# Another order for the opening loads, for the rows of the last stage, and another queue for the last store

**Trace summary.** The page is one execution under the profiler, slowest core; times in us unless marked ns, Lnnn a source line. Parts: engine busy times, 40 slices in busy tenths (PEclk is TensorE's granted clock), DMA queues, the critical chain, the costliest instruction groups (busy, mean ns, idle before and its releaser), DMA issues.

```text
span 1849.2 us, 14879 instructions
## 1 busy us (share of the span) xinstructions
PE 1752.8 (95%) x4925; PEld 902.7 (49%) x4925; DVE 1716.4 (93%) x2225; ACT 1686.0 (91%) x1409; POOL 70.4 (4%) x120
## 2 busy tenths in 40 slices
PE   5877999999999999999999999999999999999996
PEld 3433434343444444444444444444444577767774
DVE  6999999999999999999999999999999699999998
ACT  8999999999999999999999999999998477677774
POOL 0000000000000000000000000000000000000000
PEclk8998999999999999999999999999999999999998
DMA  7555777787778886768676766656665899999993
GB/s 310 205 181 219 287 272 294 268 298 255 287 248 309 284 293 243 268 247 288 224 273 203 273 256 244 233 219 230 224 233 205 322 388 404 399 364 393 406 399 149
DMA packets 77741, 513.15 MB, mean 277 GB/s; under 512 B 9312, under 2 KB 10208, under 8 KB 18912
## 3 DMA queue, kind: packets, MB, share of 16 engines
q1 hardware_dynamic: 67104, 481.78, 69.3%
q0 software_dynamic: 10560, 30.42, 5.7%
HBM read 494.34 MB, written 17.83 MB: 277 GB/s over the span
## 4 chain that ended last, share of the span: by engine, by line
ACT 45%; PE 30%; DVE 15%; issue 8%; DMA 2%; SPq 0%; POOL 0%; DVEq 0%; ACTq 0%
ACT wt L412 16%; ACT wt L424 14%; ACT wt L418 14%; PE acc L897 10%; PE acc L924 5%; DVE pair_lo L777 5%; DVE wt L605 3%; PE acc L981 3%; PE acc L979 3%; PE acc L980 3%; PE acc L989 3%; DVE wt L611 2%; DMA pair<-in_adj 2%; PE acc L937 1%; DVE row L850 1%
## 5 line engine op out<-in xcount | busy, mean ns | idle before, releaser
L897 PE MATMUL acc<-wt,msg 128*128 128x512 f32 x2048 | 924.4, 600 | 65.0 <-DVE wt L611 64.9
L897 PEld LDWEIGHTS acc<-wt,msg 128*128 128x128 f32 x2048 | 387.3, 192 | 571.0 <-issue 481.4
L605 DVE SCALAR_TENSOR_TENSOR wt<-pair,wt 128x2048 f32<-128x2048 f32 x256 | 585.5, 2287 | 84.4 <-ACT wt L418 84.0
L611 DVE SCALAR_TENSOR_TENSOR wt<-pair,wt 128x2048 f32<-128x2048 f32 x256 | 584.5, 2284 | 0.0
L412 ACT ACTIVATE wt<-pair 128x2048 f32<-128x2048 f32 x256 | 485.0, 1895 | 11.0 <-DMA pair<-in_adj 9.8
L424 ACT ACTIVATE wt<-wt 128x2048 f32<-128x2048 f32 x256 | 485.1, 1895 | 1.7 <-DVE wt L605 1.7
L418 ACT ACTIVATE wt<-wt 128x2048 f32<-128x2048 f32 x256 | 484.9, 1894 | 0.0
L492 ACT ACTIVATE pair_hi<-pair 128x1024 fp32r<-128x1024 f32 x220 | 224.2, 1052 | 49.4 <-PE acc L981 47.9
L777 DVE TENSOR_TENSOR pair_lo<-pair,pair_hi 128x1024 fp32r<-128x1024 f32 x220 | 258.9, 1216 | 3.1 <-ACT pair_hi L492 1.7
L937 PE MATMUL acc<-other,tan 128*128 128x512 f32 x528 | 237.4, 592 | 0.0
L924 PE MATMUL acc<-pair,tan 128*128 128x512 f32 x456 | 205.0, 592 | 0.0
(11 more groups left out here) (143 smaller groups left out, 649.3 us busy)
## 6 DMA issues: line engine op xcount, KB each, us to landing
pair<-in_adj SPq DMA_DIRECT2D x389, 1024.0 KB, 5.1
other<-in_adj SPq DMA_DIRECT2D x66, 1024.0 KB, 6.9
early_sums<-part POOLq DMA_DIRECT2D x36, 256.0 KB, 4.2
tan<-in_x_cols SPq DMA_DIRECT2D x4, 1024.0 KB, 13.5
x_in<-in_x_cols POOLq DMA_DIRECT2D x16, 256.0 KB, 3.6
x_rows<-row POOLq DMA_DIRECT2D x16, 256.0 KB, 5.6
x_in<-x_rows POOLq DMA_DIRECT2D x16, 256.0 KB, 6.4
part<-early_sums POOLq DMA_DIRECT2D x16, 256.0 KB, 7.2
```

What stands on the lines that cost most here:

```text
L605: v.scalar_tensor_tensor(buf, pair[n % NA][:, :, :], 0.5, buf, ALU.subtract, ALU.mult).then_inc(z_ready, 1)
L611: v.scalar_tensor_tensor(buf, pair[n % NA][:, :, :], 1.0, buf, ALU.is_lt, ALU.mult).then_inc(w_ready, 1)
L897: last = mm(acc0[odd][:, :], msg[:, b, t, :], wt[(i * NB + b) % NX][:, t, :], start=(b == 0 and t == 0), stop=(b == NB - 1 and t == T - 1))
```

**Starting point.**

- time, median of 3 runs: 1851.17 us (1849.61 to 1851.56)
- profiled execution, its own time: 1851.06 us
- its span in the trace: 1849.2 us
- PE busy: 1752.8 us (95%)
- DVE busy: 1716.4 us (93%)
- ACT busy: 1686.0 us (91%)
- chain that ended last: ACT 45%, PE 30%, DVE 15%, issue 8%, DMA 2%

**Computes.**

```python
# x: 8192 x 128, adj: 8192 x 8192, all float32
def layer0(z, dist, W, B):
    msg = z @ W + B
    sens = exp(-(1.0 / dist - 1.0) ** 2 / 0.5)
    return where(dist < 1.0, sens, 0.0) @ msg

def layer1(x, adj, weight, bias):        # hyperbolic graph layer, curvature 1
    h = proj(mobius_matvec(weight, x))
    h = proj(mobius_add(h, proj(expmap0(bias))))
    support = adj @ logmap0(h)           # the tangents of all rows are needed
    xt = relu(logmap0(proj(expmap0(support))))
    return proj(expmap0(xt))

x = layernorm(x + layer0(x, adj, W0, B0))
x = layernorm(x + layer1(x, adj, w1, b1))
```

**Change tried.** x arrives in five pieces instead of four (two of 0.5 MB, then three of 1 MB), and the loads of the opening are issued in another order: the third block of adj comes before the small constants and before the second piece of x, and the last three pieces come between the loads of later blocks. The second stage goes through the rows in the order `ROWS`, which ends with row 8 (10 blocks) instead of row 15 (6 blocks); the blocks in it are the same. Landings are at least 16 slots apart instead of 14, and three of ScalarE's landing stages come one slot later. The last row's output is stored by SyncE's queue; the others stay on GpSimd's.

```diff
--- before.py
+++ after.py
@@ -84,7 +84,9 @@
 OWN = [[n % NB for n, (g, _, _) in JOBS.items() if g is None and n // NB == i] for i in range(NB)]
 LOADED = [n for n, (g, _, _) in JOBS.items() if g is not None]
 
-LATE = [(r, b) for r in range(NB) for b in range(NB) if (r, b) not in EARLY]
+
+ROWS = (0, 1, 2, 3, 4, 7, 6, 5, 13, 9, 15, 11, 12, 10, 14, 8)
+LATE = [(i, b) for i, r in enumerate(ROWS) for b in range(NB) if (r, b) not in EARLY]
 
 
 def accumulator(g):
@@ -121,10 +123,10 @@
 
 
 LAND_VECTOR = (4, 9, 10, 12, 14, 16, 16, 17, 20, 21)
-LAND_SCALAR = (9, 12, 13, 19)
-
-
-LAND_APART = 14
+LAND_SCALAR = (9, 13, 13, 20)
+
+
+LAND_APART = 16
 LAND_FROM = [2 * ROW_ENDS[0]]
 for r in range(1, NB):
     LAND_FROM.append(max(2 * ROW_ENDS[r], LAND_FROM[-1] + LAND_APART))
@@ -132,6 +134,10 @@
 LAND_TENSOR = 2
 assert all(LAND_FROM[r] + LAND_TENSOR <= 2 * ROW_ENDS[r + 1] for r in range(NB - 1))
 SLOTS = LAND_FROM[-1] + max(LAND_VECTOR)
+
+
+X_PIECES = (0, 2, 4, 8, 12, 16)
+X_AHEAD = {4: 2, 6: 3, 8: 4}
 
 PRE_LINKS = 8
 LIFT_LINKS = 26
@@ -201,7 +207,7 @@
 
         small_loaded = sem("small_loaded")
         eye_loaded = sem("eye_loaded")
-        xcol_loaded = [sem(f"xcol_loaded{i}") for i in range(4)]
+        xcol_loaded = [sem(f"xcol_loaded{i}") for i in range(len(X_PIECES) - 1)]
         adj_loaded = [sem(f"adj_loaded{i}") for i in range(NA)]
         other_loaded = [sem(f"other_loaded{i}") for i in range(NO)]
         xin_loaded = sem("xin_loaded")
@@ -209,6 +215,7 @@
         part_loaded = [sem(f"part_loaded{i}") for i in range(2)]
         x1_stored = sem("x1_stored")
         out_stored = sem("out_stored")
+        last_stored = sem("last_stored")
         bias_sq = sem("bias_sq")
         bias_exp = sem("bias_exp")
         hb_ready = sem("hb_ready")
@@ -305,19 +312,21 @@
                 k = (i * NB + b) % NA
                 sp.dma_start(pair[k][:, :, :], adj[i, b]).then_inc(adj_loaded[k], 16)
 
+            def columns(i):
+
+                cols = slice(X_PIECES[i] * BLK, X_PIECES[i + 1] * BLK)
+                sp.dma_start(x_col[:, cols], x_cols[:, cols]).then_inc(xcol_loaded[i], 16)
+
             load(0, 0)
             for dst, src in ((w0_sb, w0), (b0_sb, b0), (b1_sb, b1)):
                 sp.dma_start(dst, src).then_inc(small_loaded, 16)
+            columns(0)
             load(0, 1)
-            for i in range(4):
-                cols = slice(i * N // 4, (i + 1) * N // 4)
-                sp.dma_start(x_col[:, cols], x_cols[:, cols]).then_inc(xcol_loaded[i], 16)
-                if i == 0:
-                    for dst, src in ((w1_sb, w1), (w1c_sb[:, 0:P], w1_cols), (eye_sb[:, :], eye),
-                                     (center_sb[:, :], center)):
-                        sp.dma_start(dst, src).then_inc(eye_loaded, 16)
-                if i < 2:
-                    load(0, i + 2)
+            load(0, 2)
+            for dst, src in ((w1_sb, w1), (w1c_sb[:, 0:P], w1_cols), (eye_sb[:, :], eye), (center_sb[:, :], center)):
+                sp.dma_start(dst, src).then_inc(eye_loaded, 16)
+            columns(1)
+            load(0, 3)
 
             def freed(n):
 
@@ -328,6 +337,8 @@
             for j, n in enumerate(LOADED):
                 before.setdefault(min(n + 2, NB * NB - 1), []).append((j, *JOBS[n][1:]))
             for n in range(4, NB * NB):
+                if n in X_AHEAD:
+                    columns(X_AHEAD[n])
                 for j, r, b in before.get(n, []):
                     if j >= NO:
                         sp.wait_ge(other_done, j - NO + 1)
@@ -341,7 +352,10 @@
                 else:
                     sem_, value = late_count(m - NA)
                     sp.wait_ge(sem_, value)
-                sp.dma_start(pair[(NB * NB + m) % NA][:, :, :], adj[r, b]).then_inc(adj_loaded[(NB * NB + m) % NA], 16)
+                sp.dma_start(pair[(NB * NB + m) % NA][:, :, :], adj[ROWS[r], b]).then_inc(adj_loaded[(NB * NB + m) % NA], 16)
+            sp.wait_ge(y_ready, NB)
+            sp.dma_start(out_blocks[ROWS[NB - 1]], row[:, :, :]).then_inc(last_stored, 16)
+            sp.wait_ge(last_stored, 16)
 
 
         @block.gpsimd
@@ -374,11 +388,11 @@
                     f += 1
                 if n % NB == 5:
                     store_x1(n // NB - 1)
-            pool.dma_start(x_in[:, :, :], x1_dram[0]).then_inc(y_xin_loaded, 16)
+            pool.dma_start(x_in[:, :, :], x1_dram[ROWS[0]]).then_inc(y_xin_loaded, 16)
             pool.wait_ge(part_stored, len(FLUSHES) * 16)
 
             def load_sums(i):
-                pool.dma_start(part[:, i % 2, :], part_dram[i]).then_inc(part_loaded[i % 2], 16)
+                pool.dma_start(part[:, i % 2, :], part_dram[ROWS[i]]).then_inc(part_loaded[i % 2], 16)
 
             load_sums(0)
             load_sums(1)
@@ -388,10 +402,11 @@
                     load_sums(i + 2)
                 if i + 1 < NB:
                     pool.wait_ge(y_sum_ready, i + 1)
-                    pool.dma_start(x_in[:, :, :], x1_dram[i + 1]).then_inc(y_xin_loaded, 16)
-                pool.wait_ge(y_ready, i + 1)
-                pool.dma_start(out_blocks[i], row[:, :, :]).then_inc(out_stored, 16)
-            pool.wait_ge(out_stored, NB * 16)
+                    pool.dma_start(x_in[:, :, :], x1_dram[ROWS[i + 1]]).then_inc(y_xin_loaded, 16)
+                if i + 1 < NB:
+                    pool.wait_ge(y_ready, i + 1)
+                    pool.dma_start(out_blocks[ROWS[i]], row[:, :, :]).then_inc(out_stored, 16)
+            pool.wait_ge(out_stored, (NB - 1) * 16)
 
 
         @block.scalar
@@ -879,8 +894,8 @@
 
             def messages(b):
 
-                if b % 4 == 0:
-                    pe.wait_ge(xcol_loaded[b // 4], 16)
+                if b in X_PIECES:
+                    pe.wait_ge(xcol_loaded[X_PIECES.index(b)], 16)
                 if b >= 2:
                     pe.wait_ge(msg_ready, b - 1)
                 for t in range(T):
```

**Effect.** The edit hardly moved the run time (-0.39%).

The changed kernel took 1843.49 us (median of 6 runs, 1843.09 to 1844.06), the kernel before it 1850.64 us (median of 6 runs, 1849.53 to 1851.56): 7.15 us less, a ratio of 0.9961 (95% interval 0.9949 to 0.9973). The profiled execution took 1843.09 us, its span is 1841.3 us.

The account below looks back on a forecast made before the run. ScalarE was taken to bound the first stage, TensorE the second (DMA full too). Savings of 3.5 + 0.5 + 1 + 0.5 = 5.5 us gave 1845.7 us, 8 times in 10 between 1843.0 and 1848.8 us.

Parts of the forecast that it names:

- The opening: Start of the first stage: ScalarE's waits on the third and fifth block of adj shrink or vanish, saving 3.5 us.
- The products of the second stage: Second stage, TensorE full: the same 133 blocks are multiplied, so another order of rows saves little, 0.5 us.
- The end: Last row's landing: with ten blocks there, the landing before is nearly over and the last waits for matmuls alone, saving 1 us.
- The store: Last row's store at the kernel's end: issued over SyncE's queue it takes 0.5 us less, an estimate.
- The way to the slower side: Second stage, rows 5 and 13 together: landings crowd VectorE, TensorE waits for low parts, 1854 us; chance of slower 0.04.

**Why the prediction was right, and where it was not.**

The forecast was 1845.7 us, 5.5 us less than before; measured were 1843.49 us, 7.15 us less, near the lower end of the forecast range (1843.0 us). The main cause is the opening: with its loads alone reordered the kernel took 1847.11 us instead of 1850.73, 3.6 of the 7.15 us. The last store alone on SyncE's queue gave 1.8 us. The new order of rows and the new landing tables together, without the rest, gave 1.6 us, with an interval that just holds zero. The three add up to 7.0 us. A landing is the chain of VectorE and ScalarE passes that finishes a row after its last product; the tables place its stages in slots of half a block.

**The opening, forecast 3.5 us: right.** The reasoning was that ScalarE bounds the first stage (busy 1263.96 of 1270 us from 100 to 1370 us after the change as well), that its waits on the third and the fifth block of adj are waits behind bytes queued ahead of them, and that TensorE would follow. Alone the change of the loads gave 3.6 us. In the changed kernel the third block was taken up 2.28 us earlier, with the loads alone changed 1.47 us earlier (1.6 to 2.2 were forecast). Its wait of 3.07 us fell to 0.65 us in the changed kernel, and the 1.51 us at the fifth disappeared although ScalarE was there 3.88 us earlier. The second needed its own cause: with the third block early but the last three pieces of x again ahead of the fifth, ScalarE waited 3.63 us there, took it up at 27.46 us (27.42 before the change), and the kernel lost 4.5 us, the whole gain. A wait that is removed early is worth only what the next load on the same queue lets through; moving 2 MB from ahead of the fifth block to behind it is what made the gain real. By itself that move, which was not run, could have given 1.5 us at most, an estimate from the wait of 1.51 us.

**The products of the second stage, forecast 0.5 us less: the step that failed.** The prediction held that TensorE is busy 40 of 40 us there, so that the order saves little inside. That was read from one window (1720 to 1760 us); in two stretches ahead of it TensorE stood idle for 2.0 us (1600 to 1640 us) and 1.67 us (1640 to 1680 us), waiting for VectorE: 2.6 us for low parts of split blocks and 0.9 us for the first pass of a landing. They lie in row 7 and at the start of row 8, where the landings of rows 5 and 6 ran, late behind the short rows 4 and 5 (6 and 4 blocks). First product to last took 392.5 us before and 389.8 after, 2.7 us less, and three profiles of each kind agree on it within 0.03 us. What did it is the spacing of the landings, not the order of the rows: with the landings 16 slots apart on the old order it was 389.4 us, with the new order at 14 slots 394.1 us. With the landings 14 slots apart VectorE has the low parts and more of the landings' work to do at once, and TensorE waits 3.6 us; 16 apart, 1.1 us. The spacing and the later slots of two of ScalarE's four landing stages were changed together and not taken apart.

**The end, forecast 1 us less: wrong in sign.** The prediction said that with ten blocks in the last row the landing before it is nearly over and the last one waits for its matmuls alone. The tables show what it overlooked: landings 16 slots apart fall behind wherever rows have fewer than eight blocks, and the landing of the row before the last begins at slot 254, ten slots after its row is done; the last begins at slot 270 in both kernels, six after its row. So the last landing still followed a late stage of the one before, the ninth of ten on VectorE, 1.79 us after the last product instead of 1.11. The long row at the end is nonetheless needed: with the wider spacing and the old order, ending in three rows of six blocks, where the last landing begins twelve slots after its row, that gap was 6.2 us and the kernel was 1.9 us slower than before (1852.38 against 1850.50 us). The wider spacing buys 3 us inside and costs 5 us at the end; the new order keeps the first and cuts the second to 0.7 us. Alone the new order changed nothing (1850.51 us). The two errors, 2.2 us too little inside and 1.7 us too much at the end, nearly cancel: 1.5 us forecast, 1.6 measured. That this sum fits is luck.

**The store, forecast 0.5 us: right way, mis-sized.** The forecast's 0.5 us was worked out from no row. The store alone gave 1.8 us in the times and 1.5 us in the traces. From the end of VectorE's last pass to the end of the span it was 3.95 us on GpSimd's queue and 2.45 us on SyncE's. By the page "DMA: Bandwidth & Descriptors" of the Trainium skill, section "Latency and other measured facts", the first byte comes after about 0.6 us on the hardware path (SyncE's queue) and 1 us on the software path (GpSimd's), which by itself would be an estimate of 0.4 us. The traces agree with the direction: in windows of 0.1 us the store's bytes move from 0.8 us after the start of the issue on SyncE's queue and from 1.1 us on GpSimd's. The measured 1.5 us decides the size: the issue starts 0.27 us sooner after the pass, from there to landing it is 0.3 us less (2.0 against 2.3, of which 0.2 us is the shorter issue), and from landing to the end of the span about 1 us less (0.4 against 1.4). Why that last part is longer on GpSimd's side stays open.

**The way to the slower side** was that short rows 5 and 13 side by side crowd VectorE until TensorE waits, for 1854 us. The mechanism exists, but later: with the order alone and landings 14 slots apart TensorE lost at most 0.1 us while it multiplied those two rows, and 2.5 us from 1679 to 1709 us, at the end of row 9 and in row 15, while the landing of row 13 ran. It costs 1.6 us in the products and not the 8 us between forecast and rival, and with the wider spacing only 0.2 us of the waits there are left.

**What to carry to other kernels.**

A load that an engine waits for early costs what is queued ahead of it, and so does every later load: follow each one that the bounding engine waits for, since removing the first wait alone can give nothing. Work that trails a pipeline has two prices, the crowd in the middle when it is packed and the queue at the end when it is spread; change spacing and order together and reckon the lag that builds up, row by row. For the one store that ends the kernel, measure from the last pass to the end of the span on each queue.

**What the runs showed of the hardware that was not expected.**

The changed kernel's windows show a granted clock of 1.00 from 8 to 28 us where those of before fall to 0.50 (20 to 24 us). Yet its first eight products of layer 0 took 6.58 us and the next eight 3.60 us, and eight products with 128 columns took 2.08 us at 14.89 us and 1.05 us at 27.52 us. The trace holds no record of the granted clock before 26.96 us (before the change, before 16.33 us), and a stretch without a record shows as 1.00. Twice the time for the same products fits the lower of the clock's two levels, 1.2 instead of 2.4 GHz, but no record here says so. So a 1.00 in the first microseconds does not tell the speed of the matmuls. It cost nothing here, as ScalarE waited for no result of TensorE in the first 60 us.

```profile
14.89 2.08 PE L903 MATMUL acc<-mx,tan 128*128 128x128 f32 x8 [3.33 <-DMA tan<-in_x_cols]
...
21.10 6.58 PE L912 MATMUL acc<-wt,msg 128*128 128x512 f32 x8 [4.14 <-DVE wt L626]
...
27.52 1.05 PE L903 MATMUL acc<-mx,tan 128*128 128x128 f32 x8
...
28.41 3.60 PE L912 MATMUL acc<-wt,msg 128*128 128x512 f32 x8
```

The same opening differs from execution to execution: five profiles with the old one place the start of the second stage from 1438.7 to 1440.9 us, two with the new one at 1435.7 and 1436.7 us. A gain of a microsecond in the opening can't be read from two traces alone.
